# Attention among the queries: scores and value products issued two units at a time

### What is the reference?

```python
x_norm = layernorm(x) * gamma + beta
q, k, v = heads(x_norm @ w_q), heads(x_norm @ w_k), heads(x @ w_v)
q, k = l2_normalize(q), l2_normalize(k)
align = einsum('bhqd,bhkd->bhqk', q, k)
resonance = 0.5 + 0.5 * tanh((align - 0.27) * 15.0)
modulation = resonance * gate_q[..., :, None] * gate_k[..., None, :]
fused = einsum('bhqk,bhkd->bhqd', modulation, v)
x = x + fused @ w_o + b_o
```

### What does the change do?

Only TensorE's program in `attend_self` changes. Before the loop it takes the scores of three units instead of two. The loop then goes by two units: it waits for the sigmoids of units n and n + 1, takes the scores of units n + 3 and n + 4, and then the value products of units n and n + 1, which are four products, one for each head of the group and so one for each of the four output strips. The work of the other engines, the buffers and the waits of the others stay as they are.

```diff
-                scores(0)
-                scores(1)
-                for n in range(N):
+                def values(n):
                     bg, r = divmod(n, NU)
                     kt, pair = divmod(r, PAIRS)
                     b, g = divmod(bg, G)
-                    if n + 2 < N:
-                        scores(n + 2)
-                    pe.wait_ge(r_done, n + 1)
-                    if n == 0:
-                        pe.wait_ge(v_gated, 1)
                     if r == 0 and bg >= 2:
                         pe.wait_ge(f_done, bg - 1)
                     for e in range(2):
...
                     last.then_inc(v_done, 1)
+
+                for n in range(3):
+                    scores(n)
+                pe.wait_ge(v_gated, 1)
+
+                for n in range(0, N, PAIRS):
+                    pe.wait_ge(r_done, n + PAIRS)
+                    for ahead in range(n + 3, min(n + 3 + PAIRS, N)):
+                        scores(ahead)
+                    for u in range(n, n + PAIRS):
+                        values(u)
```

### Where does the old version spend its time?

How to read it: one execution, slowest core, us unless ns; L and a number is a source line. 1 busy time by engine, 2 the same in 40 slices (tenths; PEclk the granted TensorE clock), 3 DMA queues, 4 the chain that set the end, 5 groups by cost and what they waited for, 6 DMA issues and landing times. The chain is left out here.

```text
span 2783.1 us, 40356 instructions
## 1 busy us (share of the span) xinstructions
PE 2503.6 (90%) x12550; PEld 1197.3 (43%) x12553; DVE 2249.1 (81%) x1721; ACT 2067.9 (74%) x2263; POOL 164.0 (6%) x143
## 2 busy tenths in 40 slices
PE   6999999989999985999999999999999965769595
PEld 3555555545555542333333333333333323622272
DVE  3799999989999996879898989888999966250386
ACT  2788888868888874878887888888888842446176
POOL 1111111111111100000000000000000011000100
PEclk9999999989999987999999999999999987989788
DMA  4343343333333324464545545455544431065000
GB/s 174 124 149 113 127 156 113 125 113 139 132 118 138 129 91 106 115 178 117 126 120 121 121 117 128 117 121 121 132 118 116 121 132 46 1 197 105 20 1 31
DMA packets 156577, 317.83 MB, mean 114 GB/s; under 512 B 15440, under 2 KB 15696, under 8 KB 154960
## 3 DMA queue, kind: packets, MB, share of 16 engines
q1 hardware_dynamic: 155984, 312.85, 39.1%
q0 software_dynamic: 528, 4.19, 0.4%
HBM read 199.42 MB, written 117.57 MB: 114 GB/s over the span
## 5 line engine op out<-in xcount | busy, mean ns | idle before, releaser
L780 ACT ACTIVATE a_pr<-a_sps 128x1024 f32<-128x1024 f32 x1024 | 993.4, 1023 | 195.4 <-PE a_sps L683 178.0
L820 DVE TENSOR_TENSOR a_total<-a_pr,a_total 128x2048 f32<-128x2048 f32 x440 | 1008.6, 2292 | 112.4 <-ACT a_pr L780 77.2
L368 ACT ACTIVATE c_copied<-c_sps 128x1024 bf16<-128x1024 f32 x640 | 628.1, 1024 | 177.3 <-PE c_sps L430 119.2
L683 PE MATMUL a_sps<-a_qs,a_ks 98*128 98x512 f32 x2048 | 619.2, 424 | 29.3 <-DMA a_ks<-keys_low 19.7
L683 PEld LDWEIGHTS a_sps<-a_qs,a_ks 98*128 98x128 f32 x2048 | 348.1, 190 | 506.6 <-ACT a_pr L780 437.5
L696 PE MATMUL a_ops<-a_pr,a_v 128*32 128x512 f32 x4096 | 548.7, 608 | 0.3 <-ACT a_pr L780 0.3
L468 DVE TENSOR_REDUCE c_direct<-c_sps 128x2 f32<-128x1024 f32 x384 | 465.9, 1220 | 63.8 <-PE c_sps L430 63.3
L430 PE MATMUL c_sps<-c_kh,context_qh 32*128 32x512 f32 x2048 | 332.5, 503 | 40.6 <-ACT c_copied L368 18.4
L477 DVE TENSOR_TENSOR c_top<-c_copied,c_top 128x2048 bf16<-128x2048 bf16 x300 | 365.0, 1217 | 3.8 <-ACT c_copied L368 0.9
L404 PE MATMUL c_pps<-context_parts,context_wk 128*128 128x512 f32 x1152 | 336.9, 420 | 14.1 <-DVE c_kl L462 8.0
L410 PE MATMUL c_pps<-context_wv,context_parts 128*128 128x512 f32 x1152 | 336.8, 420 | 0.0
(11 more groups left out here) (193 smaller groups left out, 1391.3 us busy)
## 6 DMA issues: line engine op xcount, KB each, us to landing
a_ks<-keys_high SPq DMA_DIRECT2D x256, 256.0 KB, 3.8
keys_high<-c_kh SPq DMA_DIRECT2D x32, 1024.0 KB, 4.5
keys_low<-c_kl SPq DMA_DIRECT2D x32, 1024.0 KB, 6.7
values<-c_vs SPq DMA_DIRECT2D x32, 1024.0 KB, 8.5
a_ks<-keys_low SPq DMA_DIRECT2D x128, 256.0 KB, 4.6
a_v<-values SPq DMA_DIRECT2D x128, 256.0 KB, 2.7
context_cx<-in_context SPq DMA_DIRECT2D x32, 768.0 KB, 4.4
a_qs<-queries_high SPq DMA_DIRECT2D x16, 256.0 KB
```

Source lines behind the costliest of these rows:

```text
L368: act.activation(copied[:, a // 2 % 2, a % 2, :], s_ps[SLOTS[n]][:, :, :].rearrange("p e k -> p (e k)"), ACT.Copy).then_inc(s_copied, 1)
L683: last = pe.matmul(s_ps[SLOTS[u]][:, e, :], ks[:, s, j, t * P:(t + 1) * P], qs[:, r, j, :], start=True, stop=True)
L780: act.activation(pr[:, u % NP, :, :], s_ps[SLOTS[u]][:, :, :], ACT.Exp).then_inc(exp_done, 1)
L820: dve.tensor_tensor(to, unit, to, ALU.add).then_inc(summed, 2)
```

### How long did it take before?

| what | us |
| --- | --- |
| median of 3 runs | 2789.31 (2788.49 to 2789.78) |
| the profiled execution, its own time | 2784.93 |
| its span | 2783.1 |
| TensorE busy in the span | 2503.6 (90%) |
| ScalarE busy in the span | 2067.9 (74%) |
| stretch 2520 to 2540 us (inside `attend_self`): TensorE busy | 20.00 |
| the same stretch: ScalarE busy | 13.60 |
| the same stretch: granted TensorE clock, share of full | 1.00 |

### What happened to the run time?

Run time went down by 1.1%.

The changed kernel takes 2757.97 us (median of 4 runs, 2756.57 to 2761.26), against 2788.9 us (2785.8 to 2789.78) for the kernel before: 30.9 us less. The ratio is 0.9893, with a 95% interval of 0.9876 to 0.991.

What follows compares the result with a forecast made beforehand. The prediction took TensorE to set the pace before and ScalarE's two sigmoids (2.22 us) after, running almost without a gap. 35 us saved, less 2 for loads and 1 for the start, gave 32 us: 2757 us, between 2752 and 2763.

Steps and rivals of the forecast that it cites:

- TensorE needs at most 2.18 us for two units, ScalarE 2.22; I take 2.2.: Attention among the queries: two units take 2.2 us, 32 times, 70 us instead of about 105, 35 us less.
- One pass of value products per two units goes.: Attention among the queries: eight value records take 1.06 us side by side; TensorE needs 2.18 us for two units, not 3.28.
- I allow 0.3 us for each of six loads, 2 us in all.: Group loads land 8.9 us after first issue, a group lasts 8.8 us; hidden loads reach the edge, costing 2 us.
- 1 us for a start that waits for two sigmoids.: Start of the attention among the queries: waiting for two sigmoids gives back 1 us of the gain.
- The forecast way to end slower: Engines take turns on scores, sigmoids, values: 4.4 us for two units, about 2825 us; chance 0.02 for slower by over 0.2%.

Runs made afterwards that it cites:

- the run with a third slot: The changed kernel with three SBUF slots for queries and keys instead of two, so a group's load starts one group earlier: 2753.03 us, ratio 0.9875.

### Why was the prediction right, and where its terms were off?

**The main cause, shown.** The value products of four heads run side by side in four column strips. In the changed kernel eight value records take 1.00 us and two units 2.12 us, where the kernel before needed 2 x 0.98 us for the values and 2 x 1.647 = 3.29 us for two units. With the same four products next to each other but in only two strips the values took 1.84 us and two units 2.97 us, and the kernel 2780.8 us; with the value products parted by scores, and all else as changed, two units took 3.29 us and the kernel 2788.11 us, as before. So of the 1.17 us saved in each step of two units, 0.85 come from the four strips, 0.32 from changing half as often between scores and value products, and nothing from the longer lead alone. The lead is needed to use it: with two units of scores ahead, the step was 2.94 us. In the run with two strips, products of one strip also added to the same output, and no run parts these two.

The Trainium skill, "TensorEngine Tiling (Array Packing)", section Key Properties, says that different tiles can execute weight loads and products in parallel. The trace agrees: the eight 32-column weight loads of a step go in together, within 0.16 us, and their eight records hold TensorE for 1.00 us, where four records in two strips held it for 0.98. The same section says that changing the tiling mode drains TensorE, and gives no time; the 0.32 us fit that, though no run here measured a drain by itself.

**"TensorE needs at most 2.18 us for two units, ScalarE 2.22; I take 2.2."** The number was nearly right, the step is 2.12 us, but the engine was not: the prediction let ScalarE's two sigmoids decide, and TensorE still sets the pace. A row of one sigmoid shows 1.11 us, yet a sigmoid whose scores lie ready starts 1.01 us after the one before, so that two need about 2.02 us. In the changed kernel every second one starts only 1.11 us after the one before, 0.04 us after its scores end. TensorE's sum, 1.12 + 1.06 = 2.18, was 0.06 too large, because a row of eight value records shows 1.06 us and the next scores start after 1.00. The expected 35 us of this term were 64 x 1.647 - 32 x 2.12 = 37.6 us.

**"One pass of value products per two units goes."** The sum was right because it took the scores of two units, 1.12 us, from the attention to the context; the reason given was incomplete. One pass less explains 0.85 us of each step; the other 0.32 us come with the fewer changes between the two kinds of product.

**"I allow 0.3 us for each of six loads, 2 us in all."** This is the mis-sized term: the waits cost 4.6 us of the stage, by the run with a third slot, whose stage was 72.2 us instead of 76.8. The mechanism was right. Both sides of the difference were off: TensorE went on 9.4 to 10.0 us after the first issue in the waits that show, not after 8.9 (a median landing time, added to the last issue, is not the time at which all six loads of a group have landed; the kernel before already took 9.4 to 9.9 us for that), and a group lasts 8.5 us, not 8.8, since the step was faster than assumed.

**"1 us for a start that waits for two sigmoids."** Too small as well. Without the load waits the stage gained 106.44 - 72.18 = 34.3 us of the 37.6, so about 3.3 us stay at its two ends. Most of it is the start. Stretches of the kernel before, then of the changed kernel (the clock is the third number from the right):

```profile
2479.00:2480.00 1.00, 1.00 (x5) 0.19 (x4) 0.00 (x0) 1.00 (x2) 0.00 (x0) 0.50 1.10 225
2480.00:2481.00 1.00, 1.00 (x5) 0.22 (x2) 0.00 (x0) 0.70 (x1) 0.00 (x0) 0.73 1.07 197
2481.00:2482.00 1.00, 1.00 (x6) 0.22 (x5) 0.00 (x0) 0.45 (x1) 0.00 (x0) 1.00 0.98 209
```

```profile
2482.00:2483.00 1.00, 0.53 (x1) 0.50 (x2) 0.00 (x0) 1.00 (x2) 0.00 (x0) 0.50 1.08 215
...
2485.00:2486.00 1.00, 1.00 (x8) 0.00 (x0) 0.00 (x0) 0.82 (x1) 0.00 (x0) 0.50 0.12 25
2486.00:2487.00 1.00, 1.00 (x6) 0.65 (x3) 0.00 (x0) 0.00 (x0) 0.00 (x0) 0.63 0.00 0
2487.00:2488.00 1.00, 1.00 (x7) 0.37 (x10) 0.00 (x0) 0.73 (x1) 0.00 (x0) 1.00 0.00 0
```

The scores after the pause, timeline of the changed kernel, then of the kernel with the value products parted:

```profile
2482.47 2.04 PE L1334 MATMUL r_s<-r_qs,r_ks 96*128 96x512 f32 x4 [0.61 <-ACT r_res L1369]
```

```profile
2479.47 1.19 PE L1334 MATMUL r_s<-r_qs,r_ks 96*128 96x512 f32 x2 [0.61 <-ACT r_res L1369]
```

Before, TensorE worked without a break from its first scores at 2476.25, and the granted clock rose from 0.50 to 1.00, from 1.2 to 2.4 GHz, between 2480 and 2481. In the changed kernel it started at 2478.93, stood still for 0.61 us before the fourth unit's scores at 2482.47 (the wait for two sigmoids), and the clock rose between 2486 and 2487. So the first loop step took 3.84 us (2482.47 to 2486.31) and the second 2.31, 1.9 us more than two steps of 2.12; before, the first unit's step took 2.65 us instead of 1.65, 1.0 us more. And until the loop began 3.54 us went by, with three units of scores and the pause, against 1.88 us for two units before. That makes 0.9 + 1.7 = 2.6 of the 3.3 us; the other 0.7 lie at the end of the stage.

That the pause held the clock down is argued from these rows; no run takes the pause alone away. The other runs fit: each of the five kernels that begin with this wait shows the pause, and in each the rise of the clock came over 3 us further behind the first scores than in the kernel before. With the value products parted, which starts the loop in the same way and then runs at the pace of before, TensorE stood still for 0.61 us, the clock rose between 2483 and 2484 after first scores at 2475.93, and the stage took 107.32 us against 106.44. So at the old pace this start cost 0.9 us, about what was allowed; it was at the new pace that it cost more.

**The sum.** 37.6 - 4.6 - 3.3 = 29.7 us, the measured gain of the stage, against 35 - 2 - 1 = 32 forecast; the 3.3 are what is left over, not measured by themselves. The two terms that give time back were together 4.9 us too small, and the gain itself was 2.6 us larger, so the errors partly cancel: that the total came out within 1 us of the middle of the forecast is in part luck.

**The forecast way to end slower**, the engines taking turns, did not happen with three units of scores ahead. With two ahead it showed in part (waits of 0.74 and 0.82 us in every step), and even then the kernel was 8.6 us faster than before (2778.73 against 2787.29).

### What carries over to other kernels?

An engine that the profile shows busy throughout can still have idle columns: where products use 32 of 128 output columns, look whether four that are independent can be issued next to each other, and in four different strips, and look for a stage of the same kernel that already shows their time. Such a reordering needs enough results ahead for the consumer to work through it; lead and strips are one change, and either alone brought little or nothing here (the kernel's time did not move with the lead alone, fell by 8.6 us with the strips and the shorter lead, and by 30.9 with both). When a loop gets a third faster, time its prefetch again from first issue to the end of the wait, not by a median landing time, because transfers that were hidden by over 4 us of slack come to the surface.

### What did the runs show of the hardware?

- Going over from scores (128 columns) to value products (32 columns) and back cost TensorE about 0.32 us for each round: the kernel before makes two rounds in two units, the kernel with four products in two strips one, and its step of two units was 2.97 us instead of 3.29. What in a round takes it is not shown.
- Value products of one strip, which here also add to the same output, queue: with two products for each of two strips the later weight loads went in two at a time, 0.43 to 0.46 us apart, and the eight records took 1.84 us; with one product for each of four strips eight loads went in within 0.16 us, and the records took 1.00 us.
- Sigmoids of 128 x 1024 whose input lies ready start every 1.01 us, though each one's row shows 1.11 us: two in a row took 2.12 us. Fifteen rows without a gap (15.96 to 16.11 us, 1.06 to 1.07 each) were paced by TensorE, so a row of a busy engine without gaps does not show that the engine is the limit.
- A group of six loads of 256 KB from SyncE was in 9.4 to 10.0 us after its first issue, before and after the change, while the median of a single query load from issue to landing was 6.7 us.
